# Wide attention: every second tile summed by DMA into two accumulators, and a later bf16 copy of the keys

### Which function is being tuned?

```python
q = query @ w_q                      # 1024 x 1024
k, v = jnp.split(context @ w_kv, 2, axis=-1)
...
scores = jnp.einsum('bhqd,bhkd->bhqk', q, k) * SCALE
attn = jax.nn.softmax(scores, axis=-1)
out = jnp.einsum('bhqk,bhkd->bhqd', attn, v)
...
return out @ w_out + b_out
```

### Which lines change?

Tiles 3, 5, ..., 47 of each unit but the last are now added by DMA (23 instead of 15), alternately into two accumulators, which lie in the room of `xn` and of `O`; GpSimd folds both at the end of the unit. What was in `O` (`outU`) is now a single buffer `out_u`, and `minus_max` is single too. For the keys of pairs 1 to 7, chunks 0 to 11, ScalarE no longer makes `k_top` from the PSUM bank right after `k_raw`, but a round later from `k_raw` in SBUF, ahead of `k_hi`. Chunk 12 and the first pair are as before.

```diff
+    def top_later(item):
+        return item[1] > 0 and item[2] < KF - 1
...
     def dma_adds(j):
-        return j // KT < LAST and j % KT % 3 == 1 and 4 <= j % KT <= 46
+        return j // KT < LAST and j % KT % 2 == 1 and 3 <= j % KT <= 47
+
+    def apart(j):
+        return j % KT // 2 % 2
...
-        total_apart = flat(xn[:, :, :]).rearrange("p (s q) -> p s q", s=2)
-        sums = m.sb("sums", [P, HALF])
+        total_apart = [flat(t[:, :, :]).rearrange("p (s q) -> p s q", s=2) for t in (xn, O)]
+        sums, out_u = m.sb("sums", [P, HALF]), m.sb("out_u", [P, HALF])
...
                 pool.wait_ge(summed, sum_count[n * KT + KT - 1])
                 if n < LAST:
-                    pool.wait_ge(dma_summed, dma_sums[n])
+                    pool.wait_ge(dma_summed[1], dma_sums[n][1])
+                    pool.tensor_tensor(total[:, n % 2, :, :], total[:, n % 2, :, :], total_apart[1],
+                                       ALU.add).then_inc(half_folded, 1)
+                    pool.wait_ge(half_folded, n + 1)
+                    pool.wait_ge(dma_summed[0], dma_sums[n][0])
                 else:
                     pool.wait_ge(dve_summed, dve_sums)
-                pool.tensor_tensor(total[:, n % 2, :, :], total[:, n % 2, :, :], total_apart, ALU.add).then_inc(folded, 1)
+                pool.tensor_tensor(total[:, n % 2, :, :], total[:, n % 2, :, :], total_apart[0],
+                                   ALU.add).then_inc(folded, 1)
...
                     pool.wait_ge(exped, j + 1)
                     if sum_count[j] > 16:
-                        pool.wait_ge(dma_summed, sum_count[j] - 16)
-                    if n >= 1 and not dma_adds(j - 3):
+                        pool.wait_ge(dma_summed[apart(j)], sum_count[j] - 16)
+                    if n >= 1 and kt < 7:
                         pool.wait_ge(folded, n)
-                    now = prob[:, j % RING, :, :]
-                    if not dma_adds(j - 3):
-                        pool.dma_start(total_apart, now).then_inc(dma_summed, 16)
+                    now, to = prob[:, j % RING, :, :], total_apart[apart(j)]
+                    if kt < 7:
+                        pool.dma_start(to, now).then_inc(dma_summed[apart(j)], 16)
                     else:
-                        pool.dma_start(total_apart, now, accum_op=ALU.add).then_inc(dma_summed, 16)
+                        pool.dma_start(to, now, accum_op=ALU.add).then_inc(dma_summed[apart(j)], 16)
...
                 elif kind == "k":
                     c, to = chunk(item[2]), later_columns(item[2])
-                    act.activation(k_raw[n % 2][:, to], PS[:, bank_of(item), 0:to.stop - to.start], ACT.Copy)
-                    act.activation(k_top[:, c], PS[:, bank_of(item), 0:c.stop - c.start], ACT.Copy).then_inc(kept, 1)
+                    raw = act.activation(k_raw[n % 2][:, to], PS[:, bank_of(item), 0:to.stop - to.start], ACT.Copy)
+                    if top_later(item):
+                        raw.then_inc(kept, 1)
+                    else:
+                        act.activation(k_top[:, c], PS[:, bank_of(item), 0:c.stop - c.start], ACT.Copy
+                                       ).then_inc(kept, 1)
...
             def round_hi(item):
                 c = chunk(item[2])
+                if top_later(item):
+                    act.wait_ge(kept, hi_count[item])
+                    act.activation(k_top[:, c], k_raw[item[1] % 2][:, later_columns(item[2])], ACT.Copy
+                                   ).then_inc(topped, 1)
+                    act.wait_ge(topped, top_number[item])
                 act.wait_ge(dve_freed, dve_count[item])
...
             def copy_out(n):
                 dve.wait_ge(pv_done, (n + 1) * KT)
-                if n >= 2:
-                    dve.wait_ge(side_filled, filled_count[("y", n - 2)])
-                dve.tensor_copy(outU[:, n % 2, :], PS[:, PV, :]).then_inc(out_copied, 1)
+                if n >= 1:
+                    dve.wait_ge(side_filled, filled_count[("y", n - 1)])
+                dve.tensor_copy(out_u[:, :], PS[:, PV, :]).then_inc(out_copied, 1)
```

More of the change, by code:

```diff
@@ L2050, in wide_heads_and_experts @@
                 lo_of[r + 2].append(item)
+    def top_later(item):
+        return item[1] > 0 and item[2] < KF - 1
+    top_number = {item: i + 1 for i, item in enumerate(item for items in hi_of for item in items if top_later(item))}
     first_hi, first_lo = [("k", 0, 0), ("k", 0, 1)], [("k", 0, 0)]
@@ L2108, in dma_adds @@
     def dma_adds(j):
-        return j // KT < LAST and j % KT % 3 == 1 and 4 <= j % KT <= 46
-    sum_count, by_pool, by_dve, by_dma = [], 0, 0, 0
+        return j // KT < LAST and j % KT % 2 == 1 and 3 <= j % KT <= 47
+    def apart(j):
+        return j % KT // 2 % 2
+    sum_count, by_pool, by_dve, by_dma = [], 0, 0, [0, 0]
     for j in range(STEPS):
         if dma_adds(j):
-            by_dma += 16
+            by_dma[apart(j)] += 16
         elif dve_adds(j):
@@ L2118, in wide_heads_and_experts @@
             by_pool += 1
-        sum_count.append(by_dma if dma_adds(j) else by_dve if dve_adds(j) else by_pool)
-    dma_sums = [16 * len([j for j in range((n + 1) * KT) if dma_adds(j)]) for n in range(UNITS)]
+        sum_count.append(by_dma[apart(j)] if dma_adds(j) else by_dve if dve_adds(j) else by_pool)
+    dma_sums = [[16 * len([j for j in range((n + 1) * KT) if dma_adds(j) and apart(j) == a]) for a in range(2)]
+                for n in range(UNITS)]
     dve_sums = len([j for j in range(STEPS) if dve_adds(j)])
@@ L2139, in wide_heads_and_experts @@
         m = Mem(nc, stack, name)
-        minus_max, key_ones = m.sb("minus_max", [P, 2, HALF], F32R), wide.key_ones
+        minus_max, key_ones = m.sb("minus_max", [P, HALF], F32R), wide.key_ones
         vals = m.sb("vals", [P, VBUFS, 4, P])
@@ L2153, in wide_heads_and_experts @@
         q0 = [m.sb("q_hi0", [P, HALF], F32R), m.sb("q_lo0", [P, HALF], F32R)]
+        with ExitStack() as same_room:
+            e = Mem(nc, same_room, name, m)
+            gatesT = [e.sb(f"gatesT{h}", [2 * EXPERTS, HALF], F32R) for h in range(HALVES)]
         k_top, q_top = m.sb("k_top", [P, NCTX], BF16), m.sb("q_top", [P, 2, HALF], BF16)
@@ L2164, in wide_heads_and_experts @@
         q_hi, q_lo = [q0[0], q1[0], q2[0]], [q0[1], q1[1], q2[1]]
-        outU = O[:, :, :].rearrange("p (u t) d -> p u (t d)", u=2)
         ones_set, bo_loaded = m.sem("ones_set"), m.sem("bo_loaded")
@@ L2168, in wide_heads_and_experts @@
         side_filled, kept, dve_freed = m.sem("side_filled"), m.sem("kept"), m.sem("dve_freed")
-        hi_rounded, lo_left = m.sem("hi_rounded"), m.sem("lo_left")
+        hi_rounded, lo_left, topped = m.sem("hi_rounded"), m.sem("lo_left"), m.sem("topped")
         negated, top_ready = m.sem("negated"), m.sem("top_ready")
@@ L2177, in wide_heads_and_experts @@
         scored, exped, pv_done = m.sem("scored"), m.sem("exped"), m.sem("pv_done")
-        summed, dve_summed, dma_summed = m.sem("summed"), m.sem("dve_summed"), m.sem("dma_summed")
+        summed, dve_summed, half_folded = m.sem("summed"), m.sem("dve_summed"), m.sem("half_folded")
+        dma_summed = [m.sem("dma_summed0"), m.sem("dma_summed1")]
         folded, inverted, scaled, out_copied = m.sem("folded"), m.sem("inverted"), m.sem("scaled"), m.sem("out_copied")
@@ L2198, in wide_heads_and_experts @@
         tiles.update({
-            "gatesT": [minus_max[0:2 * EXPERTS, (LAST + 1 + h) % 2, :] for h in range(HALVES)],
+            "gatesT": [t[:, :] for t in gatesT],
             "spread_raw": ctxT[0:2 * EXPERTS, 0:EXPERTS],
@@ L2242, in scale_out @@
                 pool.wait_ge(out_copied, n + 1)
-                pool.tensor_tensor(outU[:, n % 2, :], outU[:, n % 2, :], sums[:, :], ALU.mult).then_inc(scaled, 1)
+                pool.tensor_tensor(out_u[:, :], out_u[:, :], sums[:, :], ALU.mult).then_inc(scaled, 1)
             def leave_lo(item):
@@ L2365, in side @@
                             pe.wait_ge(kept, hi_count[("q", n)])
-                        if n % HALVES == 0:
+                        if n % HALVES == 0 and not top_later(("k", p, c)):
                             pe.wait_ge(kept, hi_count[("k", p, c)])
+                        if n % HALVES == 0 and top_later(("k", p, c)):
+                            pe.wait_ge(topped, top_number[("k", p, c)])
                     for s in range(2):
@@ L2397, in side @@
                     for qt in range(QT):
-                        ins = pe.matmul(PS[:, bank_of(item), qt * D:(qt + 1) * D], outU[:, n % 2, qt * P:(qt + 1) * P],
+                        ins = pe.matmul(PS[:, bank_of(item), qt * D:(qt + 1) * D], out_u[:, qt * P:(qt + 1) * P],
                                         wo[:, n // HALVES % 2, :], start=True, stop=True)
@@ L2426, in subtract_maxima @@
                     r = 32 * (b + s)
-                    i = pe.matmul(PS[:, b + s, :], key_ones[r:r + 32, :], minus_max[r:r + 32, n % 2, :],
```

(11 more changed lines are left out.)

### What did one profiled run look like?

How to read it: one execution, slowest core, us unless ns; L and a number is a source line. 1 busy time by engine, 2 the same in 40 slices (tenths; PEclk the granted TensorE clock), 3 DMA queues, 4 the chain that set the end, 5 groups by cost and what they waited for, 6 DMA issues and landing times.

```text
span 3723.7 us, 58225 instructions
## 1 busy us (share of the span) xinstructions
PE 3381.1 (91%) x21696; PEld 1317.0 (35%) x21696; DVE 2540.3 (68%) x4290; ACT 2265.4 (61%) x2759; POOL 2413.0 (65%) x1549
## 2 busy tenths in 40 slices
PE   5867999999999899978999999999999999999999
PEld 2332222222222234423344444444444444444444
DVE  6858888888888735965666666666666666665842
ACT  4757888888888863665555555555555555554422
POOL 3124665656656502108898898989989899899800
PEclk8968999999999999979999999999999999999999
DMA  4220002002000100623444444444444444456100
GB/s 137 54 40 15 1 1 37 1 8 30 1 1 1 53 1 5 224 77 81 88 98 97 103 95 92 103 97 98 99 92 99 102 96 95 93 125 150 28 0 6
DMA packets 106448, 244.52 MB, mean 66 GB/s; under 512 B 13476, under 2 KB 29942, under 8 KB 105494
## 3 DMA queue, kind: packets, MB, share of 16 engines
q0 software_dynamic: 32400, 117.98, 16.5%
q1 hardware_dynamic: 73772, 122.82, 11.6%
HBM read 88.15 MB, written 34.64 MB: 33 GB/s over the span
## 4 chain that ended last, share of the span: by engine, by line
PE 63%; DVE 10%; issue 6%; POOL 6%; ACT 5%; DMA 3%; SPq 0%; POOLq 0%; DVEq 0%; ACTq 0%
PE PS L2440 15%; PE PS L1646 10%; PE PS L2414 8%; PE PS L1591 7%; POOL att_total L2289 5%; PE PS L2369 4%; PE PS L1623 4%; DVE att_top_piece L1878 3%; DMA k_xn<-att_prob 3%; PE PS L2387 2%; DVE att_top_piece L2641 2%; PE PS L546 2%; PE PS L340 2%; PE PS L559 1%; PE PS L348 1%
## 5 line engine op out<-in xcount | busy, mean ns | idle before, releaser
L2289 POOL TENSOR_TENSOR att_total<-att_total,att_prob 128x1024 f32<-128x1024 f32 (+1 forms) x537 | 1321.4, 2461 | 129.7 <-ACT att_prob L2568 93.0
L2641 DVE TENSOR_REDUCE att_top_piece<-PS 128x1 f32<-128x512 f32 (+1 forms) x1560 | 969.1, 665 | 352.6 <-PE PS L2369 350.0
L2568 ACT ACTIVATE att_prob<-PS 128x1024 f32<-128x1024 f32 x816 | 793.0, 1022 | 628.3 <-PE PS L2414 536.4
L1781 ACT ACTIVATE att_prob<-PS 128x1024 f32<-128x1024 f32 (+2 forms) x912 | 892.1, 1004 | 171.8 <-PE PS L1623 168.9
L1878 DVE TENSOR_REDUCE att_top_piece<-PS 128x1 f32<-128x512 f32 (+1 forms) x1459 | 905.4, 665 | 130.5 <-PE PS L1591 125.4
L2440 PE MATMUL PS<-att_prob,att_vals 128*64 128x512 f32 x3264 | 794.8, 607 | 5.4 <-issue 4.6
L1646 PE MATMUL PS<-att_prob,cross_Vst 128*32 128x256 f32 (+1 forms) x5544 | 506.9, 431 | 2.4 <-issue 0.5
L1493 POOL TENSOR_TENSOR att_stage<-att_stage,att_run 128x512 f32<-128x512 f32 x150 | 190.9, 1273 | 403.0 <-ACT att_stage L1760 402.8
L2369 PE MATMUL PS<-att_k_top,att_q_top 64*128 64x512 bf16 (+1 forms) x1664 | 326.1, 390 | 117.8 <-DVE att_top_piece L2641 107.7
L1591 PE MATMUL PS<-cross_Kstack,cross_Qmax 49*128 49x512 bf16 (+1 forms) x1664 | 323.3, 386 | 96.0 <-DVE att_top_piece L1878 33.5
L2414 PE MATMUL PS<-att_q_hi,att_k_hi 64*128 64x512 f32 x1632 | 397.2, 483 | 10.5 <-ACT att_prob L2568 7.8
(11 more groups left out here) (324 smaller groups left out, 3465.8 us busy)
## 6 DMA issues: line engine op xcount, KB each, us to landing
k_xn<-att_prob POOLq DMA_DIRECT2D x225, 512.0 KB, 4.6
att_vals<-values SPq DMA_DIRECT2D x192, 256.0 KB, 2.7
values<-att_prob SPq DMA_DIRECT2D x14, 1024.0 KB, 4.1
values<-cross_Vall SPq DMA_DIRECT2D x10, 1024.0 KB, 4.2
cross_Kstack<-kparts SPq DMA_DIRECT2D x36, 204.0 KB
f_w<-in_f_w SPq DMA_DIRECT2D x24, 256.0 KB, 4.1
kparts<-cross_Vst SPq DMA_DIRECT2D x24, 128.0 KB, 1.8
att_vals<-values SPq DMA_DIRECT2D x16, 192.0 KB, 3.2
```

What stands on the lines that cost most here:

```text
L1781: act.activation(prob[:, j % RING, par, :, lo:HALF], PS[:, 2 * (e % 2):2 * (e % 2) + 2, lo:HALF], ACT.Exp, scale=scale).then_inc(exped, 1)
L2289: pool.tensor_tensor(so_far, so_far, prob[0:rows, j % RING, :, :], ALU.add).then_inc(summed, 1)
L2568: act.activation(prob[:, j % RING, :, :].rearrange("p a b -> p (a b)"), PSf[:, b:b + 2 * HALF], ACT.Exp, scale=scale).then_inc(exped, 1)
L2641: dve.tensor_reduce(top_piece[:, n % 2, s * QT + qt, c:c + 1], PS[:, bank_of(item, s), 0:w], AX, ALU.max).then_inc(dve_freed, 1)
```

### How long did it take before?

| | before |
|---|---|
| time, median of 3 runs | 3730.92 us (3727.69 to 3734.76) |
| the profiled execution: its time / its span | 3725.45 us / 3723.7 us |
| TensorE (PE) busy | 3381.1 us, 91% |
| VectorE (DVE) busy | 2540.3 us, 68% |
| ScalarE (ACT) busy | 2265.4 us, 61% |
| GpSimd (POOL) busy | 2413.0 us, 65% |
| granted TensorE clock, mean | 0.972 |
| share of 16 DMA engines: software queue / hardware queue | 16.5% / 11.6% |
| DMAs of a tile into the second accumulator (L2278, L2276) | 225, median 4.6 us from issue to landing |

### What did the forecast say?

The prediction took TensorE to bound the wide attention, busy 372.86 of 400 us. About 40 us from 84 shorter stalls, plus some 3 us for GpSimd's relief (5 at most), gave 3688 us, range 3668 to 3718 us.

### Faster or slower?

The kernel now needs 1.3% less time.

| | before | after |
|---|---|---|
| time, median | 3732.84 us (4 runs, 3727.69 to 3735.81) | 3682.82 us (4 runs, 3676.10 to 3688.03) |
| ratio, 95% interval | | 0.987 (0.9853 to 0.9887) |
| span of the profiled execution | 3723.7 us | 3681.3 us |
| first to last exponential of the wide attention | 1676.9 to 3534.9, 1858.0 us | 1687.3 to 3492.4, 1805.1 us |

The medians are of four runs each; the fourth run of the kernel before moved its median from 3730.92 to 3732.84 us. The kernel became 1.3% faster, some 50 us.

The account below looks back on a forecast made before the run.

Parts of the forecast that it names:

- the path: After a key chunk in the wide attention: with k_top out of the sequence, k_step starts 0.48 us earlier; reduction and matmul follow.
- The stall and its price: TensorE's idle before the maxima matmuls after a chunk: 0.89 to about 0.4 us, 84 x 0.48 = 40 us.
- The reason: ScalarE, busy only 210.67 of 400 us, takes the moved k_top copy behind the next round's two exponentials.
- No other wait uncovered: After key chunks in the wide attention: shortening TensorE's idle 0.89 us to about 0.4 us uncovers no other wait.
- GpSimd's relief: GpSimd, busy 361.74 of 400 us, gets about 10 us less work per unit; worth some 5 us at most.
- The way to a slower kernel: DMA adds landing later than two rounds block GpSimd and stall ScalarE: 5 us a unit, 3765 us; slower 0.06.
- the share: DMA share in the wide attention: 23 accumulating DMAs a unit instead of 15 raise it from 0.45 to about 0.6.

### Why was the prediction right?

A unit here is one pair of heads with half of the queries, and units 14 and 15 are the last two; the maxima matmuls are the bf16 products of which VectorE takes maxima; the later copy is the half of the change that makes `k_top` a round later from SBUF, and the DMA half is the one that adds every second tile by DMA into two accumulators.

The forecast was 3688 us, within 3668 to 3718 us; 3682.82 us were measured, and the path was the one foretold. The main cause of the result is that VectorE gets a key chunk's PSUM bank earlier. TensorE bounds the wide attention and was idle for 0.89 us after each chunk, because VectorE's reductions, which free a bank for its next maxima tile, stood behind `k_step`, and `k_step` behind two copies by ScalarE. With only one copy ahead, the idle time was 0.40 us: 84 chunks times 0.49 us are 41 us of the 50 us by which the kernel became faster (3732.84 to 3682.82 us, ratio 0.987, 0.9853 to 0.9887). What TensorE waited for was the reduction, VectorE's next piece of work, and not the chunk's own bank: after the change `k_step` had freed that bank 0.35 us before TensorE became idle, and 0.40 us of waiting remained.

- **The stall and its price.** The prediction put 0.48 us on a chunk and 40 us on the whole, from one place of the timeline. Measured over the kernel, TensorE's idle time before the maxima matmuls fell from 107.7 to 66.8 us, 40.9 us, and with the later copy alone the kernel took 3684.07 and, in another sitting, 3687.70 us, 46 and 38 us below the kernel before beside it.
- **The reason.** That ScalarE would not miss the time of the moved copy was said, and more than that is true: with the bf16 copy made at once again, but from the SBUF copy and after the bank was given up, the kernel took 3674.11 and 3682.67 us, on both sides of the changed kernel, with units of the same length. What `k_step` waits for counts; when the second copy is made does not.
- **No other wait uncovered.** Right for both halves together: no engine waits for a DMA in the wide attention of the changed kernel. With the later copy alone ScalarE's waits on DMA sums grew from 19.9 to 32.8 us, but only in small ones where there are chunks, and the units there stayed equal.
- **GpSimd's relief: right in kind, too small in size.** The prediction allowed it 5 us at most. Alone it took 8.5 us off (ratio 0.9976, 0.9967 to 0.9985), and added to the later copy 12 us in one sitting (3687.70 to 3675.78 us) and 4 us by the first runs (46 us below the kernel before without it, 50 with it). The gain is not spread over the units, where it is nothing (110.8 and 123.4 us with and without it); 3.3 us each lie in units 14 and 15, which have no chunks. There the sums of the tiles held up the exponentials, and these TensorE: its waits for exponentials fell from 2.1 to 0 us in unit 14, where GpSimd was busy for 96.47 of 105.0 us, and from 6.5 to 2.4 us in unit 15. ScalarE's nine waits for DMA sums, 19.9 us, by which the prediction judged GpSimd, all lay in unit 14, where SyncE loads the experts' weights at the same time; that these loads delay the adds is likely from the timeline and not tested. The prediction read the waits as a sum over a long stretch and did not ask where they were. Its total had 43 us of gain, some 3 for this half, and 50 were measured; this half and the scatter of the medians cover the difference.
- **The way to a slower kernel.** DMA adds that land too late for their accumulator were named, and the share was foretold as 0.6 (0.66 was measured). With two accumulators nothing of it is seen, at a landing of 5.3 us and two rounds of two tiles, some 8.7 us, for each. With all 23 adds of a unit in one accumulator it happened in full: 3976.28 us, 6.6% slower than the kernel before, with a round of 5.2 us instead of 4.4. ScalarE then waits 732 us for DMA sums. The second accumulator is what makes the denser adds possible.
- **What the prediction did not look for.** The 0.40 us that stayed are a matter of order. With the second group of maxima tiles ahead of the chunk, the kernel before took 3657.65 us, 72 us less (ratio 0.9803, 0.9783 to 0.9823), and idle time before the maxima matmuls fell to 21.0 us. The ring of banks moves with the order, so that the next tile no longer needs the chunk's bank; what each of the two is worth was not told apart. With this order the later copy is worth 1 us in the wide attention beside the DMA half, and costs 5.3 us without it; the DMA half keeps its few us in the last units. The gain of the later copy thus belongs to the old order. The change and the order together took 3646.36 us (ratio 0.9775, 0.9758 to 0.9792), the fastest measured.

Not settled: how much the DMA half adds to the later copy. The times say 12 us in one sitting and 4 us by the first runs, the last two units 4.5 and 8.0 us in the same profiles. Early stages that neither touches vary by more than that from run to run.

### What carries over to other kernels?

Where an engine in order is late after a certain product, look at what stands ahead of its releaser in the other engines' order: handing a PSUM bank to the next engine after the first copy, with the second served from SBUF, gained 0.49 us each time, but putting the work that frees the banks ahead of the long chain took idle time before the maxima matmuls from 107.7 to 21.0 us with three changed lines, and left the first gain nearly nothing to do. A chain of DMA adds into one accumulator can't go faster than each add lands (4.6 us here, 5.2 us from one issue to the next); with a second accumulator the same adds are off the path. Before you call a wait small, ask for its places: 19.9 us over 1500 us all lay in one unit, in which they reached TensorE.

### What did the hardware show beyond that?

- The part before the wide attention is the same code in all kernels, and in the profiles its length varied by 14 us: the first wide exponential came between 1673.4 and 1687.3 us. In the first 200 us the granted clock was 0.90 in the profile of before and 0.85 in that of after, and most of the 10.4 us by which the kernel after reached the wide attention later arose there: ScalarE's 201st instruction began at 250.5 and 257.2 us. The clock does not explain all: another profile of the kernel after had 0.84 and its first wide exponential at 1675.8 us. Unit 0 ran at 0.94 and 0.99. Differences of under 10 us between whole kernels need more than one sitting here, or the lengths of stretches at full clock, of which units 2 to 13 repeat to 0.2 us.
- The step from a DMA share of 0.45 to 0.66 raised the median landing of a DMA add from 4.6 to 5.3 us and that of the value loads from 2.7 to 3.0 us, and no engine waited for either.
- Before, `k_step` waited for the second copy although it needs only the first. On why it does not run beside that copy, the Trainium skill (PSUM — Partial Sum Buffer, section "PSUM bank collisions raise a hardware error") says that two engines must not touch the same bank in the same quadrant at once, reads included; the kernel's waits keep to it, and no run here tries it.
